# A graph attention block: the segment maximum by scans over edges in place of masked maxima over tiles

## The chip, the cores and the metric

The kernel runs on one core of a Trainium2 chip. The metric is device time in microseconds (us), the median over runs; one run was also profiled, and every row below is from that execution.

## The reference, cut to what matters

A graph of 6250 nodes (256 features) and 206250 edges, sorted by destination, goes through a graph attention, a linear attention with feed-forward, and eight experts of which each node takes two. The part that is changed is the softmax over the edges that end in a node:

```python
w = jnp.sum(q[s] * k[d], axis=1) / d_k
wmax = jax.ops.segment_max(w, d, num_segments=N)
ew = jnp.exp(w - wmax[d])
denom = jax.ops.segment_sum(ew, d, num_segments=N)
alpha = ew / denom[d]
out = jax.ops.segment_sum(alpha[:, None] * x[s], d, num_segments=N)
```

## The kernel before, in words

The nodes are cut into 49 blocks of 128, and the edges into tiles of 128; a block takes 36 tiles (`CH`), in six groups of six (`GT`). After a first part (norm of all nodes, their q and k, a table of node rows in device memory), a loop of 49 steps, written out, works on three blocks at once: in step s the *front* of block s+1 (scores and their maximum), the *aggregation* of block s, and the *dense part* of block s-1 with its last experts one step later. Each engine walks the same list of stage names, `ORDER`, and issues those of its parts that bear a name; so an engine's instructions are in one fixed order and each waits on semaphores. Names that the text needs:

- `e0` to `e5` make a one-hot matrix (edge's node by edge, 128x768 a group) from the edges' destinations, which a DMA spreads over all partitions. ScalarE does it in two passes (L662, L664).
- `k0` to `k5`: TensorE multiplies the one-hot of a group by the block's keys, which are kept as three bf16 parts, three products a tile that add up in PSUM (L824). VectorE multiplies the result by the gathered q and sums (L1200, L1203), which gives the scores. With one PSUM bank a group may start when VectorE has read the group before it.
- masks: VectorE makes, tile by tile, a matrix that is 0 where the edge ends in the column's node and -2^100 elsewhere (L1186). They are woven between instructions of other chains that wait on each other. Adding the score and keeping the greatest over six running tiles (L1210, L1212), then over those (L1222, `mx`), gives one maximum per partition; TensorE turns it (`mt`, L830), VectorE ends with one shift for the whole block, and TensorE spreads it to the edges by 36 products of two columns (`me`, L835).
- `w0` to `w8`: ScalarE makes exp(mask + score - shift), four tiles each (L676). `a0` to `a8`: TensorE sums weights by gathered rows, 36 tiles of 257 columns (L850). VectorE merges the node's own row (`mg`, L1253).
- the dense part: `q`, `att`, `attT`, `o` (product with Wo, then a norm on VectorE, L1356 to L1358), `x1T` (turned, copied by ScalarE), `f1a`, `f1b`, `f2a`, `f2b` (feed-forward; behind `f2b` two norms on VectorE, L1369 to L1373), `xmT` (turned again on TensorE, copied by ScalarE at L691), `lg` (router logits, L954; VectorE takes their maximum, ScalarE the exp), `rt`, and the experts `h0` to `h3` and `y0` to `y3` (L964, L871), added by VectorE in `s0` to `s3`.

GpSimd gathers the 36 tiles' rows, each by one indirect DMA (L572); SyncE issues the other transfers.

## Time and profile before

| | |
|---|---|
| three timed runs | median 2632.53 us, 2624.95 to 2636.48 |
| the profiled execution | 2632.1 us, span from first to last instruction 2630.3 us |
| TensorE matmul busy | 2459.8 us, 94% of the span |
| VectorE busy | 2099.4 us, 80% |
| ScalarE busy | 1703.8 us, 65% |
| GpSimd busy | 1712.3 us, 65% |
| TensorE's mean granted clock | 0.99 of full |

A share of busy time is over stages of different kinds: about 260 us of first part, then a block each 47.7 us. Idle time of an engine counts only where its next instruction is one that others wait for.

### The profile page before, as it was taken

How to read it: one execution, taken by the hardware profiler on the slowest of the kernel's cores; microseconds unless marked ns; L12 is line 12 of the kernel's file. 1: busy time of each engine (PE TensorE's matmuls, PEld its weight loads, DVE VectorE, ACT ScalarE, POOL GpSimd, SP SyncE). 2: the span in 40 equal slices, each digit the busy share in tenths (PEclk: the TensorE clock that was granted, in tenths of full speed). 3: DMA queues.
4: the chain of work that ended last, by engine and by line, in shares of the span. 5: the costliest groups of instructions: out<-in, count | busy, mean ns of one | idle time of the engine just before them, and what ended most of it. 6: DMA issues, size and time to landing. Idle time of an engine off the chain costs nothing.

```text
span 2630.3 us, 57829 instructions
## 1 busy us (share of the span) xinstructions
PE 2459.8 (94%) x19800; PEld 2142.3 (81%) x19801; DVE 2099.4 (80%) x8541; ACT 1703.8 (65%) x4394; POOL 1712.3 (65%) x1781
## 2 busy tenths in 40 slices
PE   6789999999999999999999999999999999999997
PEld 6455888888888888888888888888888888888886
DVE  6445888888888887888888888888887888888864
ACT  5354766766767666667667667676676676676753
POOL 1473677777776776777777767767766777777600
PEclk9989999999999999999999999999999999999998
DMA  8873455555455555555554554554554555555600
GB/s 259 266 257 110 138 141 151 152 143 167 140 142 162 142 146 152 141 148 159 143 163 140 142 162 139 142 161 141 145 159 137 145 161 143 156 146 141 162 12 5
DMA packets 213259, 391.92 MB, mean 149 GB/s; under 512 B 60569, under 2 KB 154913, under 8 KB 212449
## 3 DMA queue, kind: packets, MB, share of 16 engines
q0 software_dynamic: 84848, 257.04, 35.7%
q1 hardware_dynamic: 120144, 116.30, 14.2%
q10 hardware_dynamic: 7968, 14.83, 1.9%
q8 instruction: 159, 2.61, 0.4%
q14 instruction: 140, 1.14, 0.1%
HBM read 366.66 MB, written 21.35 MB: 148 GB/s over the span
## 4 chain that ended last, share of the span: by engine, by line
PE 35%; ACT 26%; DVE 23%; DMA 9%; SPq 4%; issue 3%; DVEq 0%; ACTq 0%
ACT weights L676 10%; DMA onehot_t<-dst_row 8%; PE bank_d L964 7%; PE bank_d L937 7%; PE bank_d L944 7%; ACT onehot_t L662 5%; ACT onehot_t L664 4%; PE bank_d L871 3%; DVE ln_small L1288 3%; DVE max_partial L1212 3%; PE bank_d L812 2%; ACT L720 2%; PE bank_agg L850 2%; ACT h_ff L720 2%; DVE ln_small L1289 2%
## 5 line engine op out<-in xcount | busy, mean ns | idle before, releaser
L572 POOL DMA_INDIRECT gathered_rows<-node_table,src_idx x1764 | 1704.5, 966 | 723.6 <-issue 551.0
L850 PE MATMUL bank_agg<-gathered_rows,weights 128*128 128x257 f32 x3528 | 808.5, 384 | 2.1 <-ACT weights L676 2.1
L850 PEld LDWEIGHTS bank_agg<-gathered_rows,weights 128*128 128x128 f32 x3528 | 670.9, 191 | 97.1 <-issue 2.4
L676 ACT ACTIVATE weights<-far_mask,exp_bias 128x128 f32<-128x128 bf16 x1764 | 544.4, 387 | 146.0 <-PE bank_agg L850 146.0
L1212 DVE SCALAR_TENSOR_TENSOR max_partial<-far_mask,scores,max_partial 128x128 f32<-128x128 bf16 x1470 | 409.7, 347 | 8.4
L964 PE MATMUL bank_d<-xn_t,w_expert 128*128 128x128 f32 x3136 | 384.1, 278 | 4.4 <-ACT h_ff L720 0.3
L1186 DVE TENSOR_SCALAR far_mask<-iota_b,dst_local 128x128 bf16<-128x128 bf16 x1764 | 381.8, 270 | 5.4 <-DVE dst_local L1173 0.2
L964 PEld LDWEIGHTS bank_d<-xn_t,w_expert 128*128 128x128 f32 x3136 | 363.0, 193 | 15.4 <-ACT h_ff L720 9.1
L662 ACT ACTIVATE onehot_t<-onehot_t,node_id 128x768 bf16<-128x768 int16 x294 | 272.8, 928 | 91.6 <-DMA onehot_t<-dst_row 91.6
L664 ACT ACTIVATE onehot_t<-onehot_t 128x768 bf16<-128x768 bf16 x294 | 247.9, 843 | 9.3
L824 PEld LDWEIGHTS bank_scores<-block_keys,onehot_t 128*128 128x128 bf16 x5292 | 173.4, 96 | 64.1 <-issue 54.7
L937 PE MATMUL bank_d<-xn_t,w_ff 128*128 128x128 f32 x1568 | 201.6, 282 | 25.3 <-ACT xn_t L691 25.3
L824 PE MATMUL bank_scores<-block_keys,onehot_t 128*128 128x25 bf16 x5292 | 177.6, 174 | 38.4 <-ACT onehot_t L664 38.1
L720 ACT ACTIVATE h_ff<-bank_d,col_vectors 128x128 f32<-128x128 f32 x588 | 162.4, 377 | 78.0 <-PE bank_d L964 77.4
L937 PEld LDWEIGHTS bank_d<-xn_t,w_ff 128*128 128x128 f32 x1568 | 184.3, 193 | 30.6 <-ACT xn_t L691 30.6
L871 PE MATMUL bank_d<-w_expert,h_ff 128*128 128x256 f32 x784 | 185.3, 379 | 0.0
L944 PE MATMUL bank_d<-w_ff,h_ff 128*128 128x256 f32 x784 | 181.1, 384 | 0.0
L691 ACT ACTIVATE xn_t<-bank_d 128x256 f32<-128x256 f32 x147 | 54.2, 369 | 166.0 <-PE bank_d L892 166.0
L944 PEld LDWEIGHTS bank_d<-w_ff,h_ff 128*128 128x128 f32 x784 | 145.0, 190 | 17.7
L871 PEld LDWEIGHTS bank_d<-w_expert,h_ff 128*128 128x128 f32 x784 | 141.5, 190 | 15.2
L706 ACT ACTIVATE h_ff<-bank_d,col_vectors 128x128 f32<-128x128 f32 x392 | 110.9, 365 | 33.1 <-PE bank_d L937 33.1
L1288 DVE TENSOR_SCALAR ln_small<-ln_small 128x1 f32<-128x1 f32 x441 | 120.1, 272 | 11.0
(200 smaller groups left out, 3085.7 us busy)
## 6 DMA issues: line engine op xcount, KB each, us to landing
onehot_t<-dst_row SPq DMA_DIRECT2D x294, 192.0 KB, 4.2
gathered_rows<-node_table,src_idx POOLq DMA_INDIRECT x1764, 2.9
own_rows<-node_table SPq DMA_DIRECT2D x49, 128.5 KB
block_x<-xn_turned SPq DMA_DIRECT2D x49, 128.0 KB
xn_t_loaded<-xn_turned SPq DMA_DIRECT2D x49, 128.0 KB
block_x<-in_xpad SPq DMA_DIRECT2D x49, 128.0 KB, 2.7
block_x<-node_table SPq DMA_DIRECT2D x49, 128.0 KB, 3.2
out<-result SPq DMA_DIRECT2D x49, 128.0 KB, 4.7
```

The source lines that it names most:

```text
L572: nc.gpsimd.indirect_dma_start(out=rows[:, par, j, :], out_offset=None, in_=table, in_offset=bass.IndirectOffsetOnAxis(ap=src_i[:, place, ...
L662: nc.scalar.activation(gap, group, ACT.Abs, bias=node_id[:, s:s + 1] if node is None else node).then_inc(G["gap"][0], 1)
L664: nc.scalar.activation(gap, gap, ACT.Relu, bias=1.0, scale=-1.0).then_inc(G["oh"][0], 1)
L676: ins = nc.scalar.activation(wgt[:, j % (RING * PT), :], farm[:, par, j, :], ACT.Exp, bias=ebias[:, par, j:j + 1])
L824: ins = pe.matmul(b_s[:, j * SM:(j + 1) * SM], onehot[:, g * GT + j, :], kcur[:, par, a * SM:(a + 1) * SM], start=(a == 0), stop=(a == 2))
L850: ins = pe.matmul(b_a[:, 0:AGG], wgt[:, j % (RING * PT), :], rows[:, par, j, 0:AGG], start=(j == 0), stop=(j == CH - 1))
L871: ins = pe.matmul(b_y[p][:, e * D:(e + 1) * D], hex_[p][:, e, m, :], s_e2[:, 2 * p + e, m, :], start=(m == 0), stop=(m == 1))
L937: ins = pe.matmul(b_d[1 + half][:, m % 4 * P:(m % 4 + 1) * P], s_w1[:, c, m * P:(m + 1) * P], xt[:, c, :], start=(c == 0), stop=(c == 1))
L944: ins = pe.matmul(b_d[0][:, 0:D], hff[:, m, :], s_w2[:, m, :], start=(m == 0), stop=(m == FC - 1))
L964: ins = pe.matmul(b_d[1 + p % 2][:, (2 * e + m) * P:(2 * e + m + 1) * P], s_e1[:, 2 * p + e, c, m * P:(m + 1) * P], xt[:, c, :], start=(c ...
L1186: return v.tensor_scalar(farm[:, par, j, :], iota_b[:, :], dloc[:, j:j + 1], -BIG, ALU.not_equal, ALU.mult)
L1212: ins = v.scalar_tensor_tensor(mx[:, k, :], farm[:, par, j, :], score[:, j:j + 1], mx[:, k, :], ALU.add, ALU.max)
```

## The change

The shift is no longer one number a block but the maximum of the node's own edges. Scores are turned (TensorE, `g1`), so that a tile lies in one partition's row; VectorE scans each row forward and backward with a carry that breaks where the destination changes, then scans the tiles' ends, then scans the rows again with what was carried in (`g1`, `g2`, `g3`, with a small transpose on TensorE ahead of each), and the result is turned back (`g4`). `mx`, `mt` and `me` fall away. The node's own score rides along as a 26th key column and a 258th column of the aggregation, and from its sum VectorE works out the weight of the own row (`mg`, three small instructions), of which ScalarE takes the exp ahead of the merge (now `mh`).

The masks are made six tiles in one instruction of 768 columns, both operands broadcast, in stages of their own (`f0` to `f5`) and into a single buffer; ScalarE's exp scales them by -2^100. The one-hots are made by VectorE in one compare a group (`e0` to `e5`), into two buffers, and their input comes by one DMA a block. The keys stay as three products a tile, in two PSUM banks in turn, so that group g may start when group g-2 was read. The cut diff:

```diff
-ORDER = """xt t0 q qphi w0 y2 w1 e0 s2 att y3 w2 s3 a0 attT nb t1 k0 e1 w3 a1 o w4 t2 a2 w5 e2 a3 w6 a4 c x1T w7 t3
-           e3 k1 f1a k2 f1b k3 f2a t4 f2b e4 a5 w8 a6 a7 a8 t5 e5 mg k4 xmT lg h0 rt h1 k5 h2 y0 cT mx h3 mt cb2 s0
+ORDER = """e0 q qphi w0 y2 e1 w1 s2 att e2 y3 w2 s3 br a0 attT e3 k0 w3 a1 o e4 k1 w4 a2 k2 e5 w5 a3 k3 w6 a4 k4 x1T w7 a5 k5
+           f1a g1 f1b w8 g2 f2a g3 f2b g4 a6 f0 a7 f1 a8 mg xmT f2 lg mh h0 rt f3 h1 h2 f4 y0 cT h3 f5 cb2 s0 y1 s1""".split()
...
+                def self_weight():
+                    act.wait_ge(M["ts"][0], at(M["ts"], s))
+                    nc.scalar.activation(sm[:, par, 5:6], sm[:, par, 4:5], ACT.Exp).then_inc(M["es"][0], 1)
...
             def keys(s, par, G, g):
                 pe.wait_ge(G["oh"][0], at(G["oh"], s, g + 1))
-                if g >= 1:
+                if g >= 2:
 
-                    pe.wait_ge(G["ku"][0], at(G["ku"], s, g))
+                    pe.wait_ge(G["ku"][0], at(G["ku"], s, g - 1))
...
+            def mask(g, G, replaced=None):
+                tiles = slice(g * GT, (g + 1) * GT)
+                if replaced is not None:
+
+                    dve.wait_ge(M["w"][0], at(M["w"], replaced, (g * GT + GT - 1) // PT + 1))
+                v.tensor_tensor(farm[:, tiles, :], iota_b[:, :].unsqueeze(1).broadcast_to([P, GT, P]),
+                                dloc[:, tiles].unsqueeze(2).broadcast_to([P, GT, P]), ALU.not_equal).then_inc(G["far"][0], 1)
...
+                v.tensor_scalar(onehot[:, par, g * GT:(g + 1) * GT, :].rearrange("p a b -> p (a b)"),
+                                spread[par][:, g * GT * P:(g + 1) * GT * P], node, None, ALU.is_equal).then_inc(G["oh"][0], 1)
...
+                def tile_scans():
+                    dve.wait_ge(M["t1"][0], at(M["t1"], s))
+                    link(v.tensor_tensor_scan(fwd[:, :], brk[:, 0:P], t_scores, -BIG, ALU.add, ALU.max))
...
+                def self_gap():
+                    _, _, link, close = chain_of(dve, M["gap"], s)
+                    dve.wait_ge(M["wu"][0], at(M["wu"], s))
+                    link(v.tensor_scalar(c(0), b_a[:, D:D + 1], 0.5, None, ALU.max))
+                    link(v.reciprocal(c(1), c(0)))
+                    close()
+                    v.tensor_tensor(c(4), b_a[:, D + 1:D + 2], c(1), ALU.mult).then_inc(M["ts"][0], 1)
```

TensorE's rows around the two norms of one block, before: L937 and L944 are the feed-forward, L850 the aggregation, L824 a group of keys, L892 `xmT`, L954 `lg`, L964 the experts.

```order
L937 MATMUL bank_d<-xn_t,w_ff 128x128 x8
L824 MATMUL bank_scores<-block_keys,onehot_t 128x25 x18
L944 MATMUL bank_d<-w_ff,h_ff 128x256 x8
L850 MATMUL bank_agg<-gathered_rows,weights 128x257 x16
L824 MATMUL bank_scores<-block_keys,onehot_t 128x25 x18
L892 MATMUL bank_d<-ident_f,block_rows 128x128 x2
L954 MATMUL bank_d<-w_router,xn_t 128x8 x2
L964 MATMUL bank_d<-xn_t,w_expert 128x128 x16
```

The same place with the change (L982, L989 feed-forward, L895 aggregation, L937 `xmT`, L999 `lg`, L1009 experts, the rest the transposes of `g1` to `g4`):

```order
L982 MATMUL bank_d<-xn_t,w_ff 128x128 x8
L869 MATMUL bank_max<-ident_f,forward_max 1x36
L870 MATMUL bank_max<-ident_f,backward_max 1x36
L989 MATMUL bank_d<-w_ff,h_ff 128x256 x4
L874 MATMUL bank_max<-ident_f,carry_rows 36x1
L875 MATMUL bank_max<-ident_f,carry_rows 36x1
L989 MATMUL bank_d<-w_ff,h_ff 128x256 x4
L879 MATMUL bank_max<-ident_f,backward_max 128x36
L895 MATMUL bank_agg<-gathered_rows,weights 128x258 x12
L937 MATMUL bank_d<-ident_f,block_rows 128x128 x2
L999 MATMUL bank_d<-w_router,xn_t 128x8 x2
L1009 MATMUL bank_d<-xn_t,w_expert 128x128 x24
```

Sixteen aggregation products and a group of keys stood between `f2b` and `xmT`; twelve and one small transpose stand there now, and no group of keys lies among the experts.

VectorE's rows from the end of the norms to the router, before: L1373 writes what `xmT` turns, L1253 is the merge, L1379 the logits' maximum.

```order
L1373 TENSOR_SCALAR block_rows<-block_rows,ln_small 128x256
L1375 TENSOR_TENSOR block_rows<-block_rows 128x256
L1253 SCALAR_TENSOR_TENSOR aggregate<-own_rows,softmax_cols,bank_agg 128x257
L1200 TENSOR_TENSOR score_products<-bank_scores,gathered_rows 128x150
L1203 TENSOR_REDUCE scores<-score_products 128x6
L1212 SCALAR_TENSOR_TENSOR max_partial<-far_mask,scores,max_partial 128x128 x6
L1379 TENSOR_REDUCE router_small<-bank_d 128x1
```

With the change: L1468 answers to L1375, L1292 to L1294 are `g4`, L1242 a group of masks, L1311 to L1314 `mg`, L1472 the logits' maximum, L1319 the merge.

```order
L1468 TENSOR_TENSOR block_rows<-block_rows 128x256
L1292 TENSOR_TENSOR start_and_max<-start_scores,bank_max 128x36
L1293 TENSOR_TENSOR gathered_rows<-start_scores,start_and_max 128x36
L1294 TENSOR_TENSOR exp_bias<-scores,start_and_max 128x36
L1242 TENSOR_TENSOR far_mask<-iota_b,dst_local 128x768 x2
L1311 TENSOR_SCALAR softmax_cols<-bank_agg 128x1
L1312 RECIPROCAL softmax_cols<-softmax_cols 128x1
L1314 TENSOR_TENSOR softmax_cols<-bank_agg,softmax_cols 128x1
L1242 TENSOR_TENSOR far_mask<-iota_b,dst_local 128x768
L1472 TENSOR_REDUCE router_small<-bank_d 128x1
L1319 SCALAR_TENSOR_TENSOR aggregate<-own_rows,softmax_cols,bank_agg 128x257
```

The three instructions of `mg` stand behind `g4` and two groups of masks, and the logits' maximum behind a third. ScalarE's rows with the change, there: L732 `f1a` and `f1b`, L701 weights `w8`, L708 the exp of the own row's weight, L717 the copy of `xmT`, L738 the router's exp.

```order
L732 ACTIVATE h_ff<-bank_d,col_vectors 128x128 x8
L701 ACTIVATE weights<-far_mask,exp_bias 128x128 x4
L708 ACTIVATE softmax_cols<-softmax_cols 128x1
L717 ACTIVATE xn_t<-bank_d 128x256
L738 ACTIVATE router,router_small<-bank_d,router_small 128x8
L746 ACT_TABLE_LOAD
L746 ACTIVATE h_ff<-bank_d,col_vectors 128x128 x8
```

The exp at L708, which waits for `mg`, is new at this place and stands ahead of the copy of `xmT`; before, ScalarE came to that copy straight from a one-hot.

## Rows read from the trace of the kernel before

**Rows 1.** The page: busy us (share of the span) and instructions, all engines.

```profile
PE 2459.8 (94%) x19800; PEld 2142.3 (81%) x19801; DVE 2099.4 (80%) x8541; ACT 1703.8 (65%) x4394; POOL 1712.3 (65%) x1781
```

**Rows 2.** A stretch of one block, mid-run: length, busy (instructions) by engine, PEclk, DMA share, GB/s.

```profile
1300.90:1348.60 47.70, 46.23 (x391) 41.05 (x391) 40.56 (x168) 32.80 (x85) 35.05 (x37) 1.00 0.54 151
```

**Rows 3.** Timeline of TensorE, first part of a block: start, length, what, [idle before].

```profile
1322.89 1.14 PE L906 MATMUL bank_d<-xn_t_loaded,w_mix_q 128*128 128x128 f32 x8
...
1330.54 0.60 PE L824 MATMUL bank_scores<-block_keys,onehot_t 128*128 128x25 bf16 x18 [0.30 <-ACT onehot_t L664]
...
1333.67 5.36 PE L850 MATMUL bank_agg<-gathered_rows,weights 128*128 128x257 f32 x24
1340.22 2.05 PE L937 MATMUL bank_d<-xn_t,w_ff 128*128 128x128 f32 x16 [0.53 <-ACT xn_t L691]
```

**Rows 4.** Timeline, second part of the same block, TensorE and VectorE.

```profile
1348.42 7.10 PE L850 MATMUL bank_agg<-gathered_rows,weights 128*128 128x257 f32 x32
1348.62 0.42 DVE L1369 TENSOR_TENSOR block_rows<-bank_d,block_rows 128x256 f32<-128x256 f32 x1 [1.19 <-PE bank_d L944]
...
1355.46 0.43 DVE L1375 TENSOR_TENSOR block_rows<-block_rows 128x256 f32<-128x256 f32 x1
...
1356.70 0.61 PE L954 MATMUL bank_d<-w_router,xn_t 128*128 128x8 f32 x4 [0.47 <-ACT xn_t L691]
...
1369.70 1.04 PE L835 MATMUL bank_max<-shift_parts,onehot_t 128*128 128x2 bf16 x36
```

**Rows 5.** Timeline of VectorE behind the product with Wo, and a run of six.

```profile
1333.87 0.42 DVE L1356 TENSOR_TENSOR block_rows<-bank_d,block_rows 128x256 f32<-128x256 f32 x1 [0.42 <-PE bank_d L926]
...
1337.49 0.47 DVE L1358 SCALAR_TENSOR_TENSOR block_rows<-block_rows,ln_small,row_vectors 128x256 f32<-128x256 f32 x1
...
1340.42 1.69 DVE L1212 SCALAR_TENSOR_TENSOR max_partial<-far_mask,scores,max_partial 128x128 f32<-128x128 bf16 x6
```

**Rows 6.** Groups by line and shape, whole run: busy us, mean ns | idle before, releaser.

```profile
L1186 DVE TENSOR_SCALAR far_mask<-iota_b,dst_local 128x128 bf16<-128x128 bf16 x1764 | 381.8, 270 | 5.4 <-DVE dst_local L1173 0.2
L662 ACT ACTIVATE onehot_t<-onehot_t,node_id 128x768 bf16<-128x768 int16 x294 | 272.8, 928 | 91.6 <-DMA onehot_t<-dst_row 91.6
L664 ACT ACTIVATE onehot_t<-onehot_t 128x768 bf16<-128x768 bf16 x294 | 247.9, 843 | 9.3
L691 ACT ACTIVATE xn_t<-bank_d 128x256 f32<-128x256 f32 x147 | 54.2, 369 | 166.0 <-PE bank_d L892 166.0
L1222 DVE TENSOR_REDUCE max_rows<-max_partial 128x128 f32<-128x768 f32 x49 | 72.8, 1486 | 1.7
L1200 DVE TENSOR_TENSOR score_products<-bank_scores,gathered_rows 128x150 f32<-128x150 f32 x294 | 91.4, 311 | 45.4 <-PE bank_scores L824 42.1 <-issue 2.7
L1356 DVE TENSOR_TENSOR block_rows<-bank_d,block_rows 128x256 f32<-128x256 f32 x49 | 20.8, 425 | 39.4 <-PE bank_d L926 39.4
L1346 DVE TENSOR_TENSOR attn<-bank_d,attn_den 128x128 f32<-128x128 f32 x98 | 23.9, 285 | 1.7
L1239 DVE TENSOR_TENSOR exp_bias<-scores,bank_max 128x36 f32<-128x36 f32 x49 | 9.4, 192 | 2.5 <-PE bank_max L835 0.9
L983 PE MATMUL bank_d<-ident_f,router 128*8 128x128 f32 x49 | 13.4, 273 | 0.0
```

**Rows 7.** Timeline of TensorE in the last block, where nothing lies beside the norms.

```profile
2606.75 0.69 PE L892 MATMUL bank_d<-ident_f,block_rows 128*128 128x128 f32 x2 [6.88 <-DVE block_rows L1373]
```

**Rows 8.** Stretches with idle TensorE, and the work behind them (columns as in rows 2).

```profile
141.90:144.90 3.00, 0.02 (x1) 0.00 (x0) 0.79 (x3) 0.72 (x3) 2.09 (x4) 0.86 1.00 413
144.90:149.00 4.10, 4.09 (x22) 1.84 (x23) 0.28 (x1) 0.00 (x0) 3.19 (x4) 0.50 1.02 413
...
2599.90:2606.70 6.80, 0.00 (x0) 0.00 (x0) 6.05 (x24) 0.00 (x0) 0.00 (x0) 0.88 0.00 0
2607.90:2611.90 4.00, 3.99 (x18) 3.99 (x19) 2.23 (x13) 1.64 (x3) 0.00 (x0) 0.50 0.01 4
```

**Rows 9.** The page: the gathers on GpSimd.

```profile
L572 POOL DMA_INDIRECT gathered_rows<-node_table,src_idx x1764 | 1704.5, 966 | 723.6 <-issue 551.0
```

More of the change, by code:

```diff
@@ L31 @@
 NP = CH // PT
-LATE = 4
 RING = 3
@@ L344, in pipeline @@
             for b in range(NB):
-                step(b, b % 2, b // 2, dense=b >= 1, late=b >= 2, after=b < NB - 1, masks_ahead=b < NB - 2,
+                step(b, b % 2, b // 2, dense=b >= 1, late=b >= 2, after=b < NB - 1,
                      order=ORDER if b else FIRST)
@@ new lines, in spread_dst @@
+            def spread_dst(column, extra, par, place, G):
+                lo = sp.value_load(ctl[0:1, bass.ds(column, 1)], min_val=0, max_val=NT - CH)
+                edge = nc.s_assert_within((lo + extra) * P, 0, (NT - CH) * P, skip_runtime_bounds_check_because=(
+                    "a chunk begins at one of its block's tiles or in the padding"))
+                sp.dma_start(spread[par], dst_row[0:1, bass.ds(edge, CH * P)].broadcast_to([P, CH * P])).then_inc(
+                    G["dst"][place], 16)
@@ new lines, in group_scores @@
+            def group_scores(s, par, place, h, G, g, link):
+                dve.wait_ge(G["ke"][0], at(G["ke"], s, g + 1))
+                dve.wait_ge(G["gat"][place][g], h * G["landed"] + G["landed"])
+                tiles = slice(g * GT, (g + 1) * GT)
+                found = b_s[g % 2][:, 0:GT * KP].rearrange("p (t k) -> p t k", t=GT)
+                if G is M:
+                    v.tensor_copy(start[:, tiles], found[:, :, SM])
+                v.tensor_tensor(prod, found[:, :, 0:SM], rows[:, par, tiles, CQ:CQ + SM], ALU.mult).then_inc(G["ku"][0], 1)
+                dve.wait_ge(G["ku"][0], at(G["ku"], s, g + 1))
+                ins = v.tensor_reduce(score[:, tiles], prod, AX.X, ALU.add)
+                if G is M and g == NG - 1:
+                    ins.then_inc(G["sc"][0], 1)
+                else:
+                    link(ins)
@@ new lines, in further @@
+            def further(k, b, c):
+                s, G = k, V
+                tick, wait, link, close = chain_of(dve, V["chain"], k)
+                start_cols = selfs[:, bass.ds(b, 1)]
+                c = lambda i: sm[:, 0, i:i + 1]
+                block_edges(k, 2, k * 32 + 32, V)
+                for g in range(NG):
+                    mask(g, V)
+                    compare(k, 0, 2, k, node_id[:, bass.ds(b, 1)], V, g)
+                dve.wait_ge(V["far"][0], at(V["far"], k))
+                for g in range(NG):
+                    group_scores(k, 0, 2, k, V, g, link)
+                    for j in range(g * GT, (g + 1) * GT):
+                        kept = v_mx[:, j % GT, :]
@@ new lines, in front_alone, with step @@
+            def front_alone(s, par, h):
+                in_order(front(s, par, h), kv_steps(kv_step), order=AHEAD)
+            def step(s, par, h, dense=True, late=True, after=True, order=ORDER):
+                scores = front(s + 1, 1 - par, h + 1 if par == 1 else h) if after else {}
+                in_order(dense_parts(s - 1, 1 - par, h if par == 1 else h - 1) if dense else kv_steps(kv_step),
+                         merge_parts(s, par, h), scores, late_parts(s - 2) if late else {}, order=order)
+                if not dense:
```

518 lines of the change are left out of this document (255 added, 263 removed).

## Prediction, made before the changed kernel had run

> **What bounds the kernel now.** I read the page first [rows 1]: TensorE is busy 94% of the span, VectorE 80%, ScalarE and GpSimd 65%. Then one block's stretch from the middle [rows 2]: 47.7 us long, TensorE busy 46.2 of them at full clock. So TensorE idles 1.5 us a block, and the block costs what TensorE's list costs plus those few waits. The timeline shows where they lie: 0.30 us ahead of a group of keys and 0.53 ahead of the feed-forward, both behind ScalarE [rows 3], and 0.47 ahead of the router's logits [rows 4]. GpSimd's 36 gathers take 966 ns each and 551.0 / 1764 = 0.31 us of issue [rows 9], 46 us a block: close behind TensorE, so little could be won even if TensorE's list shrank.
>
> What the reader is to see next is the cover [rows 4]. From VectorE's first instruction of the two norms (1348.62) to the one behind their end (1355.46) are 6.84 us in which TensorE can't have the next dense product. TensorE fills them with sixteen aggregation tiles, 7.10 us, and a group of keys. In the last block nothing fills them, and the wait is 6.88 us [rows 7]. So the price of a block is in the order of the list as much as in its work.
>
> **The change part by part**, in us a block. Taken together it frees VectorE and ScalarE, and neither bounds the kernel: ScalarE loses two passes a group, 6 x (0.928 + 0.843) = 10.6 us [rows 6]; VectorE loses 36 masks (381.8 / 49 = 7.8 us by the sum of durations), five groups of maxima at 1.69 [rows 5] and the 1.49 reduction [rows 6], and gets compares, wide masks and scans. All of that is worth nothing by itself, except where it stood ahead of something TensorE waits for.
>
> *Work on TensorE.* The 36 two-column products go: 1.04 us [rows 4]. One 128-column transpose goes and six small ones come; no row has their shape, the nearest is 273 ns of duration [rows 6] in a pipelined stream. Bounds: 0 and 6 x 0.27 = 1.6; I take 0.4, as they are narrow and overlap their neighbours. A 258th column is 1/257 of some 16 us, 0.06. Sum -0.6 (from -1.0 to +0.6).
>
> *Waits that vanish.* Keys no longer stand behind ScalarE's one-hot (0.30) and between `x1T` and `f1a` now lie an aggregation group and a group of keys, more than the 0.53: -0.8.
>
> *Keys behind the first norm.* `k2` and `k3` move ahead of `x1T`. `k3` needs VectorE to have read `k1`, and VectorE does that only behind the chain of `o`. In the rows that chain is 1333.87 to 1337.96, 4.1 us with masks woven in [rows 5]; bare I take 3.8 since seven scalar instructions of the chain no longer have a mask between them (an estimate). Behind it VectorE has four more of some 0.43 (one is 1 element wide, 0.2), 1.6 together, a compare (0.35, below) and its own copy and multiply for `k1` (0.19 + 0.31 [rows 6]): 6.3 us from the product `o`. TensorE has between them `k1`, `a2`, `k2`, `a3`: twice 5.36 / 3 = 1.79 [rows 3] and twice 0.44, 4.4 us. `k3` waits 1.9 us.
>
> *The norms' cover.* `a5`, `k4` and `k5` now stand ahead of `f2b`. Behind it are one small transpose and three groups, 5.36 us [rows 3], some 0.1 more, against 6.88 [rows 7]: 1.6 us of wait, the 0.17 of overlapped start counted.
>
> *The logits.* ScalarE must now take the exp for the own row ahead of the copy of `xmT`, and that exp waits for `mg`, which on VectorE stands behind the last add of the norms (0.43 [rows 4]), the three of `g4` (0.19 each [rows 6]), two groups of masks, and has three small ones itself (0.19 at most). A wide mask: both operands broadcast, no such row. Per column the tensor_tensor rows give (425 - 285) / 128 = 1.1 ns from L1346 (one operand broadcast innermost) and L1356 [rows 6], so 768 columns are 0.285 + 640 x 1.1 ns = 0.99, some 0.95 from start to start. Bounds: 0.5 if two columns go at once, 1.49 as the strided reduction of 768 columns [rows 6]. Then 0.43 + 0.6 + 1.9 + 0.6 + 0.2 (exp) + 0.37 (copy) + 0.2 of handing over = 4.3 us from the norms' end to `lg`, of which the transpose fills 0.45: 3.8 us idle where 0.47 was, +3.4. Queued behind that copy on ScalarE are the router's exp and all gelus; they are due later and wait no more than TensorE does.
>
> The Trainium skill (VectorE: DVE Perf Modes, The perf-mode tier table) has tensor_tensor on 16-bit data in SBUF go at twice the rate. By it a wide mask is near 0.55 and this term +2.6 instead of +3.4. L1346 has 32-bit data, so no row here decides it; the sum goes by the rows.
>
> *Compares and scans.* A compare has one 16-bit source like a mask, whose duration of 270 ns at 128 columns [rows 6] holds at least 33 ns of columns if four go at once; with 640 more it is about 0.35 from start to start, or 0.95 at one a cycle. At 0.35 those in `e1` and `e2` just fit ahead of `s3`. A scan of 128 is between L1212's 1.69 / 6 = 0.28 [rows 5] and the 0.5 of two cycles a column with its start; up to that, `g1` to `g3` lie under `f1b` and the halves of the feed-forward's second product (about 1.9 us each). Both cost nothing; from 0.9 us a scan on, `g4` would be late.
>
> *Clock.* Early in the run TensorE does nothing for 3.0 us, and the next 4.1 us of work run at a granted 0.50, that is at 1.2 in place of 2.4 GHz [rows 8]. The same behind 6.8 us idle: 4.00 us at 0.50. The two new waits of 1.6 and 3.8 us lie 0.45 us apart, so I expect the same each block: 4 us at half clock do the work of 2, +2.0. The Trainium skill (TensorE: Matmul & The Clock Gate, on gaps between matmul bursts) warns against such gaps, and the trace agrees: 0.50 after both.
>
> **Sum**: -0.6 - 0.8 + 1.9 + 1.6 + 3.4 + 2.0 = +7.5, so 55.2 us a block. 47 of the 49 steps hold a front beside a dense part: +352 us. Against the profiled execution, 2632.1 us (0.4 us from the median of the runs), that gives 2984; the first part gets a few scans and two long transfers in place of six short, a few us at most. I say 2985.
>
> **The rivals.**
> *The waits without the clock* (0.15): the stall is shorter or broken up, and 1.00 holds. For it: 0.45 us of work lies within. Against it: both stretches of [rows 8]. +5.5 x 47 = +258, 2890.
> *Two columns a cycle in the masks* (0.08), the rule above: two stand ahead of `mg`, -0.8, so +6.7 x 47 = +315, 2947.
> *Compares at one column a cycle* (0.12): +0.6 each; `e1` and `e2` then push `s3` and with it `attT`, `e4` pushes `k3`: +1.8 a block more, 3070. For it: the input is int16, the output bf16, a pair that no VectorE row shows.
> *TensorE's list decides, and it is faster* (0.07): if VectorE ran so far ahead that none of the three waits arose, the block were 47.7 - 0.6 - 0.8 - 0.47 = 45.8, which the gathers' 46 allow just about: -1.7 x 47 = -80, 2552. It decides only if the two norms take less than the 5.4 us that cover them and `mg` comes within about 0.5 us of their end. Against it: the norms are a chain of instructions that wait on one another, 6.88 us long when VectorE has nothing else to do [rows 7].
> *Waits partly hidden* (0.03): about as before, within 0.5%, which is about what a measurement of this kernel can tell from no change.
>
> **How the numbers follow.** The forecast has 0.55, the rivals the chances above. Its own range is 2930 to 3050. The range of 8 in 10 goes from the rival without the clock less the quick masks, +4.7 x 47 = 2853, to compares at one column a cycle with some 20 us more for a second fall of the clock at `k3`, 3090. Faster 0.07, within 0.5% 0.03, slower 0.90.
>
> **What would show it.** Right: a block of about 55 us; TensorE idle ahead of `k3` behind VectorE's product of scores, 1.9; ahead of `xmT` behind the norms, 1.6; ahead of `lg` behind ScalarE's copy, 3.8, that copy in turn behind the exp that waits for `mg`; a granted clock under 1.00 in the experts' first products; wide masks near 1 us. The forecast fails if the masks or the compares are not what the nearest rows say, if the clock holds, or if a wait that I left out (the additions ahead of `y2`, a scan) is a long one.

## The result and the profile after

The changed kernel takes **3020.3 us** (median of 4 runs, 3018.1 to 3024.2). The kernel before, run beside it, took 2634.3 us (4 runs, 2625.0 to 2636.5). The ratio is 1.1475, 95% interval 1.1443 to 1.1506, so it is 15% slower. The forecast was 2985 us, from 2850 to 3090. The profiled execution of the changed kernel took 3018.1 us, with a span of 3016.1 and a mean granted clock of 0.928.

The page, busy time by engine, against [rows 1]:

```profile
PE 2615.5 (87%) x18283; PEld 2241.9 (74%) x18284; DVE 1858.4 (62%) x6251; ACT 1238.5 (41%) x3806; POOL 1740.8 (58%) x1782
```

VectorE and ScalarE did get the relief that the change offers: 241 and 465 us less. TensorE has 1517 instructions fewer and is busy 156 us longer, and also waits more. Busy time that grows while work shrinks is the first sign of the clock. The same stretch as in [rows 2]:

```profile
1300.90:1348.60 47.70, 41.96 (x272) 36.78 (x273) 28.37 (x95) 18.39 (x58) 31.09 (x32) 0.89 0.42 112
```

In 47.7 us TensorE is busy 42.0, not 46.2, and holds only 272 instructions, not 391. The timeline of TensorE shows where a block now loses time, to be laid beside [rows 3, 4]:

```profile
1355.43 1.99 PE L895 MATMUL bank_agg<-gathered_rows,weights 128*128 128x258 f32 x8
1359.10 0.60 PE L849 MATMUL bank_scores<-block_keys,onehot_t 128*128 128x26 bf16 x18 [1.68 <-DVE score_products L1259]
...
1372.44 5.49 PE L895 MATMUL bank_agg<-gathered_rows,weights 128*128 128x258 f32 x24
1379.21 0.44 PE L937 MATMUL bank_d<-ident_f,block_rows 128*128 128x128 f32 x2 [1.28 <-DVE block_rows L1466]
1382.93 1.02 PE L999 MATMUL bank_d<-w_router,xn_t 128*128 128x8 f32 x4 [3.28 <-ACT xn_t L717]
1383.81 7.67 PE L1009 MATMUL bank_d<-xn_t,w_expert 128*128 128x128 f32 x48
```

Three waits stand there: 1.68 us ahead of `k3`, 1.28 ahead of `xmT`, 3.28 ahead of `lg`. Behind the last, the logits take 1.02 us where they took 0.61. One block later the wait ahead of `k3` is the same, but the eight records of the aggregation behind it take 3.20 us, not 1.99, at a granted clock of 0.59 (third column from the end):

```profile
1414.39 0.60 PE L849 MATMUL bank_scores<-block_keys,onehot_t 128*128 128x26 bf16 x18 [1.68 <-DVE score_products L1259]
1414.85 3.20 PE L895 MATMUL bank_agg<-gathered_rows,weights 128*128 128x258 f32 x8
```

```profile
1414.90:1418.20 3.30, 3.30 (x24) 2.51 (x21) 1.44 (x6) 0.00 (x0) 2.38 (x4) 0.59 0.44 124
```

From one block's query product to the next it is 55.3 and 57.4 us by turns there, 56.3 in the mean of 47 blocks. The kernel before has 48.3 in the mean of the same blocks, with single blocks from 47.5 to 51.2: the 47.7 of [rows 2] is a short one.

The stretches around `lg` in the block shown first, with the granted clock in the same column:

```profile
1379.20:1382.93 3.73, 0.44 (x2) 0.20 (x2) 3.59 (x10) 0.47 (x2) 3.12 (x3) 0.79 0.39 100
1382.93:1386.50 3.57, 3.57 (x16) 3.57 (x17) 2.52 (x14) 1.64 (x3) 2.65 (x4) 0.50 0.39 111
```

What holds the logits is read from the timeline of VectorE and ScalarE, upwards from the copy at 1382.51:

```profile
1380.09 1.83 DVE L1242 TENSOR_TENSOR far_mask<-iota_b,dst_local 128x768 bf16<-128x768 bf16 x2
...
1382.21 0.16 DVE L1314 TENSOR_TENSOR softmax_cols<-bank_agg,softmax_cols 128x1 f32<-128x1 f32 x1
...
1382.40 0.20 ACT L708 ACTIVATE softmax_cols<-softmax_cols 128x1 f32<-128x1 f32 x1 [11.87 <-DVE softmax_cols L1314]
1382.51 0.37 ACT L717 ACTIVATE xn_t<-bank_d 128x256 f32<-128x256 f32 x1
```

ScalarE stands idle for 11.87 us at the exp of the own weight. Its input was transposed since 1379.6, but the copy is queued behind that exp, which waits for `mg`, which stands behind `g4` and two wide masks. Over the run these groups (line, operation, shape, count | busy us, mean ns | idle before) give the terms their size:

```profile
L1242 DVE TENSOR_TENSOR far_mask<-iota_b,dst_local 128x768 bf16<-128x768 bf16 x294 | 270.2, 957 | 3.5
L1249 DVE TENSOR_SCALAR onehot_t<-onehot_t,node_id 128x768 bf16<-128x768 int16 x294 | 121.9, 416 | 11.2 <-DMA onehot_t<-dst_row 6.1
L1273 DVE TENSOR_TENSOR_SCAN forward_max<-segment_breaks,bank_max 36x128 f32<-36x128 f32 x49 | 20.1, 411 | 56.8 <-PE bank_max L865 56.8
L895 PE MATMUL bank_agg<-gathered_rows,weights 128*128 128x258 f32 x3528 | 876.7, 398 | 2.9 <-ACT weights L701 2.9
L1009 PE MATMUL bank_d<-xn_t,w_expert 128*128 128x128 f32 x3136 | 482.0, 327 | 0.0
L849 PE MATMUL bank_scores<-block_keys,onehot_t 128*128 128x26 bf16 x5292 | 179.1, 175 | 87.1 <-DVE score_products L1259 78.8 <-DMA block_keys<-node_keys 8.3
L937 PE MATMUL bank_d<-ident_f,block_rows 128*128 128x128 f32 x196 | 47.7, 331 | 72.8 <-DVE block_rows L1466 68.9 <-DVE block_rows L1452 3.9
L999 PE MATMUL bank_d<-w_router,xn_t 128*128 128x8 f32 x196 | 49.1, 361 | 156.0 <-ACT xn_t L717 156.0
L916 PE MATMUL bank_agg<-w_expert,block_rows 128*128 128x256 f32 x392 | 96.3, 389 | 18.8 <-DVE block_rows L1404 18.8
```

### The profile page after: what moved, and what is told of

Read it like the earlier page. It is cut to its first block, busy times and chain, and to the rows that moved or that the text cites. A ratio compares the mean times of both kernels' runs of the same rounds, so it can differ in the third digit from the quotient of the medians.

```text
span 3016.1 us, 51620 instructions
## 1 busy us (share of the span) xinstructions
PE 2615.5 (87%) x18283; PEld 2241.9 (74%) x18284; DVE 1858.4 (62%) x6251; ACT 1238.5 (41%) x3806; POOL 1740.8 (58%) x1782
## 4 chain that ended last, share of the span: by engine, by line
PE 67%; DVE 26%; issue 3%; DMA 2%; ACT 1%; SPq 0%; DVEq 0%; ACTq 0%
PE bank_d L1009 15%; PE bank_agg L895 13%; PE bank_agg L916 6%; PE bank_d L989 6%; PE bank_d L982 6%; PE bank_d L916 6%; DVE ln_small L1394 4%; PE bank_scores L849 3%; DVE far_mask L1242 3%; PE bank_d L838 3%; DVE ln_small L1395 2%; DVE ln_small L1383 2%; DVE block_rows L1404 2%; PE bank_d L999 2%; PE bank_d L971 1%
## 5 line engine op out<-in xcount | busy, mean ns | idle before, releaser
L606 POOL DMA_INDIRECT gathered_rows<-node_table,src_idx x1764 | 1732.4, 982 | 1053.8 <-issue 546.3
L895 PE MATMUL bank_agg<-gathered_rows,weights 128*128 128x258 f32 x3528 | 876.7, 398 | 2.9 <-ACT weights L701 2.9
L895 PEld LDWEIGHTS bank_agg<-gathered_rows,weights 128*128 128x128 f32 x3528 | 668.0, 196 | 94.4 <-ACT weights L701 3.7
L701 ACT ACTIVATE weights<-far_mask,exp_bias 128x128 f32<-128x128 bf16 x1764 | 550.8, 391 | 171.1 <-PE bank_agg L895 171.1
L1009 PE MATMUL bank_d<-xn_t,w_expert 128*128 128x128 f32 x3136 | 482.0, 327 | 0.0
L1009 PEld LDWEIGHTS bank_d<-xn_t,w_expert 128*128 128x128 f32 x3136 | 471.8, 242 | 6.3
L1242 DVE TENSOR_TENSOR far_mask<-iota_b,dst_local 128x768 bf16<-128x768 bf16 x294 | 270.2, 957 | 3.5
L849 PE MATMUL bank_scores<-block_keys,onehot_t 128*128 128x26 bf16 x5292 | 179.1, 175 | 87.1 <-DVE score_products L1259 78.8
L708 ACT ACTIVATE softmax_cols<-softmax_cols 128x1 f32<-128x1 f32 x49 | 9.9, 203 | 568.0 <-DVE softmax_cols L1314 568.0
L1499 DVE TENSOR_TENSOR block_rows<-bank_d,block_rows 128x256 f32<-128x256 f32 x49 | 20.8, 424 | 304.0 <-PE bank_d L1032 304.0
L989 PE MATMUL bank_d<-w_ff,h_ff 128*128 128x256 f32 x784 | 194.7, 392 | 0.0
L982 PE MATMUL bank_d<-xn_t,w_ff 128*128 128x128 f32 x1568 | 193.8, 279 | 0.5 <-ACT xn_t L717 0.5
L982 PEld LDWEIGHTS bank_d<-xn_t,w_ff 128*128 128x128 f32 x1568 | 184.2, 193 | 1.4 <-ACT xn_t L717 0.9
L999 PE MATMUL bank_d<-w_router,xn_t 128*128 128x8 f32 x196 | 49.1, 361 | 156.0 <-ACT xn_t L717 156.0
L717 ACT ACTIVATE xn_t<-bank_d 128x256 f32<-128x256 f32 x147 | 55.5, 377 | 313.8 <-PE bank_d L937 313.8
L732 ACT ACTIVATE h_ff<-bank_d,col_vectors 128x128 f32<-128x128 f32 x392 | 111.7, 368 | 162.1 <-PE bank_d L982 162.1
L999 PEld LDWEIGHTS bank_d<-w_router,xn_t 128*128 128x128 f32 x196 | 44.5, 316 | 167.8 <-ACT xn_t L717 167.8
L989 PEld LDWEIGHTS bank_d<-w_ff,h_ff 128*128 128x128 f32 x784 | 141.3, 190 | 19.3
```

Source lines behind the costliest of these rows:

```text
L606: nc.gpsimd.indirect_dma_start(out=rows[:, par, j, :], out_offset=None, in_=table, in_offset=bass.IndirectOffsetOnAxis(ap=src_i[:, place, ...
L701: ins = nc.scalar.activation(wgt[:, j % (RING * PT), :], farm[:, j, :], ACT.Exp, bias=ebias[:, par, j:j + 1], scale=-BIG)
L849: ins = pe.matmul(b_s[g % 2][:, j * KP:(j + 1) * KP], onehot[:, par, g * GT + j, :], kcur[:, par, a * KP:(a + 1) * KP], start=(a == 0), st ...
L895: ins = pe.matmul(b_a[:, 0:n], wgt[:, j % (RING * PT), :], rows[:, par, j, 0:n], start=(j == 0), stop=(j == CH - 1))
L982: ins = pe.matmul(b_d[1 + half][:, m % 4 * P:(m % 4 + 1) * P], s_w1[:, c, m * P:(m + 1) * P], xt[:, c, :], start=(c == 0), stop=(c == 1))
L989: ins = pe.matmul(b_d[0][:, 0:D], hff[:, m, :], s_w2[:, m, :], start=(m == 0), stop=(m == FC - 1))
```

## The experiments

All times are medians. The kernel before was timed again beside each group of runs (2620 to 2632 us), and the ratios are to that. "A block" is the difference to the changed kernel's 3020.3 us, divided by 47. Where runs of different groups are compared, the length of a block in their traces is given too, the mean from query product to query product over 47 blocks; the changed kernel has 56.3 there.

The first four runs each undo or move one thing in the order of the changed kernel. None of them changes what is computed.

**Exp behind the copy.** The exp of the own weight gets its own name `es`, which only ScalarE has (in the list of the first part it stays directly behind `mg`):

```diff
-... a8 mg xmT f2 lg ...        (mg: VectorE's part and ScalarE's exp)
+... a8 mg xmT es f2 lg ...     (mg: VectorE's part; es: ScalarE's exp)
```

> One edit to the changed kernel: ScalarE's exp of the own row's weight stands behind the copy of xmT in its list, not ahead of it. Theory (the logits wait because ScalarE is held at that exp by the masks on VectorE): TensorE's wait ahead of the logits falls from 3.3 us to about 0.5 us; the feed-forward still stands behind the copy alone, the router's exp and the gelus behind the exp of the own weight, so some 1.5 us of wait come back ahead of the product behind the first half (h2) or none if the first gelu is in time; 1.7 us a block less, 2940 us, or 4.3 us a block less, 2820, if the clock then holds too. Rival (the copy is late by the norms, not by the exp): the wait stays at 3 us or more and the time within 0.5% of 3020.

Measured 2856.1 us, ratio 1.0851 (1.0822 to 1.0880), 3.5 us a block less. TensorE in this run:

```profile
1370.18 0.61 PE L999 MATMUL bank_d<-w_router,xn_t 128*128 128x8 f32 x4 [0.47 <-ACT xn_t L717]
1370.64 3.82 PE L1009 MATMUL bank_d<-xn_t,w_expert 128*128 128x128 f32 x32
1376.27 2.05 PE L1009 MATMUL bank_d<-xn_t,w_expert 128*128 128x128 f32 x16 [1.81 <-ACT h_ff L746]
```

The wait ahead of the logits is back at 0.47, and the experts' 48 go in 5.7 us, not 7.67. Part of the gain is given back: the exp still waits for `mg` and now holds the first gelu, so `h2` waits 1.81 us (60.8 us over the run, 1.3 a block). The late engine was never ScalarE itself but what stood ahead of `mg` on VectorE. The result lies between the two sizes that the theory gave; the rival falls.

**Masks behind the router.**

```diff
-g4 a6 f0 a7 f1 a8 mg xmT f2 lg mh h0 rt f3 h1 h2 f4 y0
+g4 a6 a7 a8 mg xmT lg mh h0 rt f0 f1 f2 f3 h1 h2 f4 y0
```

> One edit to the changed kernel: the three groups of wide masks that stand between the gate's parts and the router's part of VectorE's list (f0, f1, f2) move behind rt. Theory (two wide masks of 0.96 us stand ahead of the own row's maximum and so ahead of the logits): the wait ahead of the logits falls from 3.3 us by 2 x 0.96 to about 1.4 us, 1.9 us a block, 2930; with the clock held at 1.00 behind it another 2 us, 2835. Rival (the masks are needed for the aggregation soon after and come too late there): a new wait ahead of the aggregation tiles of the next step and no gain, within 0.5% of 3020. Under the theory of two columns a cycle the masks would be 0.5 us and the gain 1.0; the profile has 957 ns for one.

Measured 2871.3 us, ratio 1.0913 (1.0872 to 1.0954), 3.2 us a block less:

```profile
1374.61 0.61 PE L999 MATMUL bank_d<-w_router,xn_t 128*128 128x8 f32 x4 [1.55 <-ACT xn_t L717]
1375.08 7.23 PE L1009 MATMUL bank_d<-xn_t,w_expert 128*128 128x128 f32 x48
```

The wait falls by 1.73 us, which is near two masks of 0.96 and not two of 0.5. The clock still falls behind 1.28 and 1.55 us of idle time, only later and more briefly in this block (7.23 us for the 48). No new wait arises at the aggregation: the masks had room elsewhere.

**`k1` ahead of `o`.**

```diff
-attT e3 k0 w3 a1 o e4 k1 w4 a2 k2
+attT e3 k0 w3 a1 k1 o e4 w4 a2 k2
```

> One edit to the changed kernel: in the one order that all engines follow, the scores of key group 1 (k1) stand ahead of the attention's output product (o), so that VectorE reads them before the chain of additions and the norm behind o, not after it. Theory (k3 waits 1.68 us because VectorE's read of k1 stands behind that chain): the wait ahead of k3 goes, and the second fall of the clock that some blocks show behind it: 1.7 us a block and up to 1 us of clock, 2900 to 2945. Rival (the chain is then later by what VectorE does for k1 first, and x1T or f1a waits instead): within 0.5% of 3020.

Measured 2903.2 us, ratio 1.1036 (1.1007 to 1.1065), 2.5 us a block less. In the groups of this run the wait on VectorE is gone, and the aggregation is busy 34 us less:

```profile
L849 PE MATMUL bank_scores<-block_keys,onehot_t 128*128 128x26 bf16 x5292 | 177.2, 173 | 6.8 <-DMA block_keys<-node_keys 6.8
...
L895 PE MATMUL bank_agg<-gathered_rows,weights 128*128 128x258 f32 x3528 | 842.4, 386 | 2.9 <-ACT weights L701 2.9
```

1.68 us of wait and 34.3 / 48 = 0.7 of clock make 2.4 of the 2.5. The chain behind `o` starts later by VectorE's 0.8 us for `k1`, and nothing waits for that.

**`a5` back as cover**, with its weights `w8`.

```diff
-x1T w7 a5 k5 f1a g1 f1b w8 g2 f2a g3 f2b g4 a6
+x1T w7 k5 f1a g1 f1b g2 f2a g3 f2b g4 a5 w8 a6
```

> One edit to the changed kernel: the aggregation group a5, with its weights w8, moves back from ahead of f2b to behind it, as cover of the two norms. Theory (the transpose xmT waits 1.3 us because the cover is one group too short): the wait goes, and 1.3 us a block with it, 2960; the wait ahead of the logits stays at about 3.3 us. If the two gaps together made the clock fall, it may hold now: then 2 us a block more, 2865. Rival (the group is missing as cover where it stood, and k5, f1a or the scans wait): within 0.5% of 3020 or above.

Measured 2932.8 us, ratio 1.1153 (1.1120 to 1.1186), 1.9 us a block less. The cover is whole again and no wait stands ahead of `xmT`:

```profile
1400.55 0.38 PE L937 MATMUL bank_d<-ident_f,block_rows 128*128 128x128 f32 x2
1404.06 0.97 PE L999 MATMUL bank_d<-w_router,xn_t 128*128 128x8 f32 x4 [3.13 <-ACT xn_t L717]
```

The clock still falls behind the 3.13 alone, and the experts' groups are no quicker (493.8 us in all, against 482.0). But `a3` behind the wait of `k3`, where some blocks had run at half clock, takes 1.99 us in the stretch read, although that wait is as long as ever, and the aggregation is busy 36 us less over the run (840.2, near the 835.5 with all four, where that wait is gone). So the clock falls behind a gap of 1.68 us in some blocks of one kernel and in hardly any of another.

**All four together.** The diffs above, all at once.

> The four edits of the runs before together, on the changed kernel: k1 ahead of o, a5 and w8 behind f2b again, the masks f0 to f2 behind rt, the exp of the own weight behind the copy of xmT. Apart they gave 2.5, 1.9, 3.2 and 3.5 us a block against the changed kernel. Theory (three waits and the clock are all that the change lost, and they lie in the order alone): no wait over 0.6 us ahead of k3, xmT, lg and h2, the granted clock near 1.00, a block of 46 to 47.5 us, 2555 to 2625 us, so at or below the kernel before. Rival (the removed masks or the scans cost TensorE something themselves, or the gathers' 46 us a block now bound it): all waits gone but 48 us a block or more, 2650 or above.

Measured **2591.2 us**, ratio 0.9888 (0.9868 to 0.9907): 1.1% faster than the kernel before. It is the version that beats both, by a small margin. One block of it is 47.08 us, from logits to logits:

```profile
1349.80 0.61 PE L999 MATMUL bank_d<-w_router,xn_t 128*128 128x8 f32 x4 [0.47 <-ACT xn_t L717]
1350.27 5.60 PE L1009 MATMUL bank_d<-xn_t,w_expert 128*128 128x128 f32 x48
...
1363.31 1.97 PE L916 MATMUL bank_agg<-w_expert,block_rows 128*128 128x256 f32 x8 [0.37 <-DVE block_rows L1404]
...
1380.35 0.60 PE L849 MATMUL bank_scores<-block_keys,onehot_t 128*128 128x26 bf16 x18 [0.23 <-DVE score_products L1259]
...
1396.88 0.61 PE L999 MATMUL bank_d<-w_router,xn_t 128*128 128x8 f32 x4 [0.47 <-ACT xn_t L717]
```

Its blocks are 47.1 us in the mean, 1.2 less than the 48.3 of the kernel before, so the loss in the loop lay in the order, and the rival (masks or scans cost TensorE something themselves) falls. What stays lost lies ahead of the loop: the first dense block begins at 277.8 us, where it began at 261.5 before. The four gave 11.0 us a block one by one and 9.1 together; exp and masks act on the same wait.

**Three without the exp's edit.** As all four together, but the exp ahead of the copy again.

> Three of the four edits (k1 first, a5 back, masks late), with ScalarE's exp of the own weight ahead of the copy again, as in the changed kernel. Theory (with the masks gone from ahead of the own row's maximum, the exp keeps the copy back only by the three parts of g4, the three small instructions of mg and itself, some 1.1 us): the wait ahead of the logits is about 1.5 us instead of the 0.47 us of all four edits, 1.0 us a block, 2640 us, so the exp's edit was worth 1.0 and not the 3.5 us it gave alone; the clock holds. Rival (the exp alone decides, as in its own run): 3 us a block or more, 2735.

Measured 2630.5 us, ratio 0.9991 (0.9975 to 1.0008), no difference to the kernel before. The wait ahead of the logits is 1.36 us where all four leave 0.47. The exp's edit is worth (2630.5 - 2591.2) / 47 = 0.8 us here (0.9 in the traces, 48.0 against 47.1 us a block; 0.6 by the ratios), and 3.5 when alone.

**Products that nobody reads.** In the changed kernel, ahead of the wait of `lg`:

```diff
 def p_logits():
+    for i in range(12):
+        pe.matmul(b_e[:, 0:P], s_e1[:, i % EXP, 0, 0:P], s_e1[:, i % EXP, 1, 0:P], start=True, stop=True)
     pe.wait_ge(d_xmT[0], at(d_xmT, b))
```

> One addition to the changed kernel: twelve products of 128 x 128 whose result nobody reads stand in TensorE's list ahead of the router's logits, where it is idle for 3.3 us. They take about 12 x 0.12 = 1.4 us at full clock, 2.9 at half, inside the idle time. Theory (the idle time makes the granted clock fall to 0.50 behind it, which costs the experts' first products 2 to 2.6 us a block): added work makes the kernel faster, the 48 products of the experts go from 7.7 to 8.3 us down to 5.7 to 6.5, about 2900 to 2930 us. Rival (the experts' products are slow for another reason, their weights or ScalarE): no change, or longer where the added products reach past the wait, 3010 or above. Between them: two idle pieces of 1.3 and 1.9 us remain, and the clock still falls; then no change either, and the run shows by the granted clock which it is.

Measured 2891.3 us, ratio 1.1037 (1.1008 to 1.1066). More work makes the kernel 129 us faster, 2.7 us a block:

```profile
1381.01 0.44 PE L937 MATMUL bank_d<-ident_f,block_rows 128*128 128x128 f32 x2 [1.28 <-DVE block_rows L1468]
1381.28 2.84 PE L998 MATMUL bank_extra<-w_expert 128*128 128x128 f32 x24
1384.73 0.61 PE L1001 MATMUL bank_d<-w_router,xn_t 128*128 128x8 f32 x4 [0.61 <-ACT xn_t L717]
1385.20 5.60 PE L1011 MATMUL bank_d<-xn_t,w_expert 128*128 128x128 f32 x48
```

The 48 records of the experts take 5.60 us again, and the stretch from 350 to 2400 us has a mean granted clock of 0.99. (A product of these is two records, so twelve take 2.84 us, not the 1.4 of the expectation; it still fits into the wait.) Behind 1.28 and 0.61 us of idle time with products between them the clock holds here.

**And ten more ahead of `k3`.**

```diff
 pe.wait_ge(G["oh"][0], at(G["oh"], s, g + 1))
+if g == 3:
+    for i in range(10):
+        pe.matmul(b_e[:, 0:P], identf[:, :], identf[:, :], start=True, stop=True)
 if g >= 2:
```

> The changed kernel with twelve products that nobody reads ahead of the logits, as in the run with the filler, and ten more ahead of the fourth group of keys (k3), where TensorE is idle for 1.68 us. Theory (the fall of the clock behind k3 is caused by that idle time): the 3.4 us that the eight aggregation products behind k3 take in one block out of two go to 2.0, about 0.7 us a block, 2891 to 2858 us, with the granted clock at 1.00. Rival (the ten products only take time): 2891 or above.

Measured 2883.7 us, ratio 1.0942 (1.0915 to 1.0969), 7.6 us less than with one filler. That is under 0.5%, and the ratios of the two groups would make it 25 us, so the times alone don't size it. The traces say more:

```profile
1357.62 2.39 PE L846 MATMUL bank_extra<-ident_f 128*128 128x128 f32 x20
...
1360.31 1.99 PE L898 MATMUL bank_agg<-gathered_rows,weights 128*128 128x258 f32 x8
```

The products behind `k3` go at full clock (granted 1.00 over 350 to 2400 us), and the aggregation's busy time falls from 875.3 us to 845.4, 0.6 a block. But the ten products take TensorE 0.4 us past the end of the wait (from `a3` to `k3` 4.05 us, where it was 3.67). A block is 53.2 us, where it was 53.5 with one filler, so about 0.3 us is left of the gain; the first dense block begins 5.8 us later in this run, which hides most of it in the time. The fall behind `k3` is caused by its gap in this kernel; the filler was too long to gain more by it.

**The kernel before with `a5` moved.** Nothing else is changed in it:

```diff
-x1T w7 t3 e3 k1 f1a k2 f1b k3 f2a t4 f2b e4 a5 w8 a6
+x1T w7 a5 w8 t3 e3 k1 f1a k2 f1b k3 f2a t4 f2b e4 a6
```

> The kernel before, with the aggregation group a5 and its weights w8 ahead of the feed-forward's first product, as the changed kernel has them; nothing else is changed. Theory (the order alone costs what was put down to the norms' cover): a wait of 7.10 x 3/4 + 0.45 against 6.88 less 0.17, about 1.1 us, ahead of xmT, and the 0.53 us ahead of the feed-forward goes: +0.6 us a block, 2650 us. If a gap of 1.1 us with 0.47 us behind it is enough for the clock to fall: up to 2 us a block more, 2745. Rival (the cover is worth nothing since VectorE catches up): within 0.5% of before.

Measured 2720.7 us, ratio 1.0323 (1.0298 to 1.0348), 89 us or 1.9 a block. A wait of 1.24 us stands ahead of `xmT`, and the one ahead of the feed-forward (25.3 us over the run) is gone. The other part is clock, by the group of the experts (384.1 us in the kernel before):

```profile
L964 PE MATMUL bank_d<-xn_t,w_expert 128*128 128x128 f32 x3136 | 433.0, 301 | 7.2 <-ACT h_ff L720 7.2
```

(67.0 - 6.9 - 25.3 + 0.5) / 48 = 0.7 of waits, 48.9 / 48 = 1.0 of clock; 0.2 are left. One group with its weights, moved by a few places, costs 3% with no other change, and the clock is about half of it.

**What bounds the version with all four.** In both halves of the feed-forward's first product:

```diff
-for c in range(2):   (start=(c == 0), stop=(c == 1))
+for c in range(1):   (start=True, stop=True)
```

> All four edits, and in both halves of the feed-forward's first product the second of the two products that add up is left out (16 products of 128 x 128 a block, 16 x 0.12 = 1.9 us of TensorE); this leaves out part of the computation. Question: what bounds the kernel with four edits, 47.1 us a block. Theory A (TensorE's list): the time falls by up to 1.9 us a block, to 2500 us, less what of the norms' cover is lost. Theory B (GpSimd, whose 36 gathers with their issue took 399.4 of 400 us in the middle of the run): it stays at 2575 to 2591 us, and TensorE gets a new wait on rows that were not gathered in time.

Measured 2573.8 us, 17 us or 0.4 a block less than all four (33 us by the ratios, 46.9 against 47.1 us a block in the traces), though eight products (16 records, 1.9 us) a block are gone: most of theory B. TensorE gets a new wait, ahead of the transpose of the scores:

```profile
PE bank_max L865 <- DVE scores L1261: 37.8, 47, 3.6
```

(us in total, times, longest). In this run VectorE's copies of the keys' result stood 29.6 us behind gathered rows that had not landed. Most blocks take 45.8 us, and every few blocks one takes 47 to 51, which brings the mean up to the gathers' pace. In the stretch from 350 to 2400 us with all four, GpSimd issues a gather every 2050 / 1567 = 1.31 us, 47.1 us for a block's 36, and waits for TensorE only 7.9 us, against 372.0 in the changed kernel.

(Left out are eight products, not sixteen: each is two records.)

**Masks of one source.** The gathers of GpSimd and the masks of VectorE, from the timelines of the version with all four:

```profile
1307.15 1.73 POOL L606 DMA_INDIRECT gathered_rows<-node_table,src_idx  x1 [0.30 <-issue]
1309.18 1.43 POOL L606 DMA_INDIRECT gathered_rows<-node_table,src_idx  x1 [0.31 <-issue]
1310.92 1.44 POOL L606 DMA_INDIRECT gathered_rows<-node_table,src_idx  x1 [0.30 <-issue]
```

```profile
1307.10 5.30 DVE L1242 TENSOR_TENSOR far_mask<-iota_b,dst_local 128x768 bf16<-128x768 bf16 x6
```

The three slow gathers of the block lie beside the six masks, and are 1.75 us longer together than three of 0.95. Two runs take the second source of the masks away, one of them with the shorter feed-forward as well. The masks then no longer tell where an edge ends, so both leave out part of the computation:

```diff
-v.tensor_tensor(farm[:, tiles, :], iota_b..., dloc[:, tiles]..., ALU.not_equal)
+v.tensor_scalar(farm[:, tiles, :], iota_b..., 0.0, None, ALU.not_equal)
```

> All four edits, and each wide mask compares the columns with the constant 0, an instruction of one source in the same place and of the same output, instead of with the destinations; this leaves out part of the computation. In the run with all four, three gathers a block took 1.73, 1.43 and 1.43 us, not 0.95, exactly beside the six wide masks (1307.10 to 1312.4 us). Theory (a mask with two sources in memory slows the gathers beside it, and the gathers bind at 47.1 us a block): all gathers about 0.95 us, mean 955 ns or less, GpSimd's 36 need 45.3 us; TensorE's own list and its waits are then the bound at 46 to 47 us a block, 2540 to 2590 us. Rival (the long gathers have another cause): three gathers a block still over 1.4 us, and 2591 us.

Measured 2587.0 us, ratio 0.9849 (0.9828 to 0.9871), against 2591.2 with all four: no difference that can be told (47.1 us a block in both traces). Yet the gathers are quick again, over the whole run and in every block read. Those beside masks of one source take 0.94 to 1.13 us, so two sources slow them and not masks as such:

```profile
L606 POOL DMA_INDIRECT gathered_rows<-node_table,src_idx x1764 | 1674.8, 949 | 696.9 <-issue 546.5 <-PE bank_agg L895 150.4
```

GpSimd now waits for TensorE 150.4 us in place of 55.2. TensorE's list with its waits is itself at 47 us a block.

> The same, and half of the feed-forward's first product left out too, as in the run before with that: both leave out part of the computation. There the gathers bound the kernel at 2573.8 us. Theory: without masks of two sources GpSimd needs 36 x (0.95 + 0.305) = 45.2 us a block and TensorE about as much, so 1.4 to 1.8 us a block less than 2573.8: 2490 to 2510 us. Rival: 2565 us or above.

Measured 2525.0 us, ratio 0.9608 (0.9589 to 0.9627): 49 us or 1.0 a block under the run with the shorter feed-forward and the masks as they were (45.8 against 46.9 in the traces). No copy waits for gathered rows any more, the wait ahead of the scores' transpose is 8.9 us in place of 37.8, and the rival falls. The gain is less than the 1.4 to 1.8 expected, since TensorE's shorter list, 45.8 us from one group of keys to the same one a block later (1301.43 to 1347.24), is the bound before the gathers' 45.2. So with all four edits two engines end level at 47.1 us a block, and 1.75 us of GpSimd's share comes from the change's own masks. To go lower, both must be relieved.

## Why the prediction was right, and where it was off

The forecast was 1.2% low. Its mechanism was borne out by an experiment for each large term; its sizes, in us a block over 47 to 49 blocks of the traces:

- *Work on TensorE*, -0.6 forecast. The six small transposes take slots of some 0.57 us (1366.14 to 1366.25 for the first, and so on), the 36 products and the old transpose gave back 1.0: about -0.5.
- *Waits that vanish*, -0.8 forecast, -1.3 found. This step read one block. Over the whole run the waits ahead of the keys were 38.1 us and ahead of the feed-forward 25.3, 63.4 / 49 = 1.3. The row of the timeline had 0.30 for the first where the mean was 0.78 (ScalarE itself stood 91.6 us behind the transfers of `dst_row` in the run, [rows 6]). By the same half microsecond the block of [rows 2] was shorter than the mean.
- *Keys behind the first norm*, +1.9 forecast, 78.8 / 47 = 1.68 found. VectorE needs 6.1 us from `o` (1352.97 to 1359.10), as worked out; `k3` waits for it.
- *The norms' cover*, +1.6 forecast, (68.9 - 6.9) / 48 = 1.29 found. From the end of `f2b` (1372.33) to `xmT` (1379.21) are again 6.88 us, of which the transpose and the three groups fill 5.60. The step had 5.46, and added 0.17 for an overlapped start that doesn't lengthen the wait.
- *The logits*, +3.4 forecast, 156.0 / 48 - 0.47 = 2.8 found. The chain is the one forecast: exp, `mg`, two masks, at 957 ns each. The step's sum of 4.3 us from the norms' end to `lg` was 3.7 in the trace (1379.19 to 1382.93): the two masks took 1.74 from start to start, not 1.9, and exp, copy and handing over 0.5, not 0.77.
- *Clock*, +2.0 forecast, some 3.4 found: 2.3 at the experts (482.0 against 372.0 us with all four), 0.4 at the logits, 0.7 behind `k3`. This is the term of the sum that was mis-sized most. The step gave the clock one fall a block; the second, behind `k3`, stood only in the upper end of the range, as "some 20 us more". The first was too short too: after two gaps within 5 us the logits and the first products lose together 2.7.
- *The wait ahead of `y2`* was named as one that might be missing, and it is: 0.35. The 36 two-column products between `y1` and `q` had stood beside VectorE's additions there, so their removal gave TensorE 0.9 and, by this reading of the two timelines, cost a wait of 0.35. No run tests it.

Found sum: -0.5 - 1.3 + 1.7 + 1.3 + 2.8 + 3.4 + 0.4 = +7.8. From the first block's query product to the 48th's the changed kernel takes 2647.4 us where the kernel before took 2271.8: 375.5 / 47 = 8.0, so 0.2 have no name. The forecast's 7.5 is near it in part by luck: the vanished waits, the keys, the norms' cover and the logits were off one way (1.6 together), and the work, the clock and `y2` the other (1.9).

The first part was off: "a few us at most" was 7.9 us to the first dense block (261.5 to 269.4), and not by scans or transfers. The same 7.9 us stand already ahead of TensorE's first product with `block_x` from device memory (99.9 to 107.8). The first products begin 2.9 us later (19.0 to 21.9), VectorE takes the last q and k of the nodes 5.8 us later (90.1, not 84.3), and five small instructions for the 26th key column (100.5 to 102.0) stand ahead of the write of the keys. VectorE's first compare does wait 6.1 us for its transfer of 1152 KB, but the first dense block comes no later by it. What delays the first products stays open.

The rivals. *Two columns a cycle in the masks*: falls, 957 ns for 768 columns is 1.2 ns each. The twice as high rate that the Trainium skill (VectorE: DVE Perf Modes, The perf-mode tier table) has for 16-bit tensor_tensor is not in this row. The same page (What auto-detection actually checks) asks for a step of one in every tensor, which the destinations, repeated along the innermost dimension, don't have, and with that condition the trace agrees. *Compares at one column a cycle*: falls, 416 ns. *The waits without the clock*: falls for the changed kernel, and the filler shows what the clock is worth. *Waits partly hidden*: falls with 15%. *TensorE's list decides, and it is faster*: it came true only after the order was mended. Its 2552 us wasn't reached, as the gathers and TensorE both stand at 47.1 us a block, 1.2 under the kernel before and not 1.7, and the first part lost 16 us. The prediction had taken 46 for the gathers from their mean of 966 ns, before masks of two sources lay beside them.

## What to carry to other kernels

When work is taken off engines that don't bound the kernel, the gain is in the order they can then have, and the price is in the order they get: read for each wait of the bounding engine what is queued ahead of its releaser, on every engine of the chain. A short instruction that waits for another engine (here a 0.2 us exp) should stand behind, not ahead of, the copy that feeds the bounding engine. A gap on TensorE can cost more than its length (here 0.7 us of clock behind 1.7 of wait, and 2.7 behind the two gaps at the norms), so judge an order by its gaps first, and take the mean of a wait from the whole run rather than one block.
